# First four chunks of the edge layer's rows held in the summing stage's tile, its mask loaded one stage earlier, edge statistics aggregated in three parts

## The chip, the cores and the metric

The kernel runs on one core of one Trainium2 chip. The metric is the device time of one execution in microseconds. The kernel before took 5912.57 us (median of 3 runs, 5907.83 to 5919.14). The trace comes from one profiled execution, which took 5950.78 us.

## The reference

Two graph layers over N = 12500 nodes with 64 channels and E = 212500 edges sorted by destination:

```
h = relu(layernorm(x))
x = x + segment_max(relu([h[dst], h[src] - h[dst]] @ W1 + b1) @ W2 + b2, dst)   # 0 for nodes without an edge
h = relu(layernorm(x))
e = [h[src], edge_attr] @ W1a + b1a                                             # E x 128
e = relu(bn(e, g1a, be1a)) @ W2a + b2a                                          # bn: mean and variance over all edges
s = segment_sum(e, dst)
x = x + (relu(bn([h, s] @ W1b + b1b, g1b, be1b)) @ W2b + b2b)                   # mean and variance over all nodes
```

The batch norm of the edge layer needs the statistics of all edges before the first relu can be taken; the segment sum comes behind that.

## The kernel before, in words

The kernel is six stages, each with its own tiles and semaphores. At the end of a stage all engines meet at a barrier and the semaphores are cleared (`end_phase`, L163). Edges are padded to 104 chunks of 2048 (CHUNK); a chunk is 4 blocks of 512 (BLK), so there are NBLK = 416 blocks, the last with 20 valid edges. All loops are written out by Python's `pipeline`: for each step it calls each stage function with its lag, so the program of an engine is one straight line, and an engine takes its instructions in that order.

**Stages 1 to 3** (L238 to L890) make indices and masks, the first graph layer, and the table norm_table of the normed nodes. `same_sum` in DRAM (104 x 2048, bfloat16) holds for each edge whether its destination is that of the edge before.

**Stage 4, the gather stage** (L899 to L1095), makes the edge layer's first product and its statistics. For each block k:
- SyncE (`load`, L952) loads 512 rows of edge attributes into one of 8 slots of edge_in; it waits for ScalarE's copy of block k-8.
- GpSimd (`gather`, L974) issues 4 indirect DMAs (L978), which fetch 512 rows of norm_table into one of 8 slots of pairs; it waits for TensorE's turn of block k-8 (semaphore turned). The columns of indices are in node_sums.
- ScalarE copies the edge attributes beside the gathered rows (L1035), TensorE turns the pairs (L991), ScalarE copies them out of PSUM (L1030), TensorE multiplies with W1a (L998); product k waits until VectorE has taken product k-2 from its bank (hid_made).
- VectorE (`finish`, L1076) adds the bias into the tile hid (L1082) and takes bn_stats of the block (L1085): 6 values a block in stats4.
- SyncE (`store`, L961) writes a full chunk, 128 x 2048 float32, 1 MB, to hid_edges in DRAM, five blocks behind its loads on the same queue. hid holds two chunks; VectorE waits for the store of the chunk two before.
- Every fourth block a tile of nodes goes through a product of its own (L1004 to L1057).

After the last block VectorE aggregates the statistics of all 416 blocks in one bn_aggr (L218 in `affine_of_norm`), ScalarE takes the root (L1072), and VectorE makes gain and shift (L219 to L224). SyncE waits for its last stores (L970). Then the barrier.

**Stage 5, the summing stage** (L1101 to L1213): for each chunk SyncE loads the rows back from hid_edges into one of HR = 4 slots of hid5 (`load`, L1127), with the masks' load right behind chunk 0's. Load k waits for the two scans of chunk k-4. ScalarE applies gain, shift and Relu in place, in two halves (L1188). TensorE spreads a row of the mask over all partitions (L1165), VectorE scans (L1215: running sum, reset where the mask is 0), TensorE turns the sums back (L1174), ScalarE copies them out (L1195), and SyncE stores the rows over hid_edges (L1141). On SyncE the order of a step n is store of chunk n-5, load of chunk n, wait for the store of chunk n-8 (L1143). GpSimd gathers each node tile's sums into node_sums (L1151) when enough chunks are out.

**Stage 6** does the node layer and writes the output.

The tile node_sums (12800 values a partition) is borrowed by earlier stages: the first 6760 values hold the normed nodes, the next 1664 the indices, and from `spare_at` on it is free in stage 4.

## Time and profile before

| | us |
|---|---|
| median of the runs | 5912.57 |
| runs, lowest to highest | 5907.83 to 5919.14 |
| profiled execution, whole | 5950.78 |
| its span, first to last instruction | 5949.0 |
| gather stage: first gather issue to last | 2903.3 to 5267.2 |
| summing stage: first instruction to last scan's end | 5295.4 to 5833.5 |
| TensorE, VectorE, ScalarE, GpSimd busy | 2498.3, 2042.3, 1385.9, 3562.3 |

Times inside the execution count from the span's start. Busy time does not hold the issuing of direct DMAs, waits or branches. An entry in brackets behind an instruction is the idle time of its engine just before it and what ended it, as the profile infers it from semaphore events. PEclk is the granted clock of TensorE, 1.00 being 2.4 GHz. DMA share is the mean busy share of 16 DMA engines.

### The profile page before, as it was taken

Reading aid. Unit: us, or ns where it says so; the run is one execution under the profiler, and the core shown is the slowest. Engines: PE = TensorE matmul, PEld = TensorE weight load, DVE = VectorE, ACT = ScalarE, POOL = GpSimd, SP = SyncE. Lnnn points to the kernel's source line nnn. Section 1 sums busy time; section 2 is a strip of 40 time slices with the busy share of each in tenths; the row PEclk is TensorE's granted clock in tenths of the full one; section 3 lists DMA queues with packets and bytes.
Section 4 is the critical chain, followed back from the end, with each engine's and each line's share of the span. In section 5 each row is a group of like instructions: output and inputs, shape, how many; then the busy total and the mean of one; then the engine's idle time right before and its main releaser. Section 6 shows DMA issues by size and latency. Waiting matters only on the chain. (4 is left out here: it accounts for less than half of the span.)

```text
span 5949.0 us, 31647 instructions
## 1 busy us (share of the span) xinstructions
PE 2498.3 (42%) x8675; PEld 1492.5 (25%) x8675; DVE 2042.3 (34%) x2739; ACT 1385.9 (23%) x2486; POOL 3562.3 (60%) x3776
## 2 busy tenths in 40 slices
PE   2114444444434444442144443444344434447766
PEld 1002222222222222221022222222222222225545
DVE  5212222222222222224322222222222222259995
ACT  6101111111111111111011111111111111138884
POOL 5566666666666666666566666666666666621112
PEclk9975556566666666665566665666666566668897
DMA  9512222222222222222233333333333333359993
GB/s 361 151 40 70 69 69 73 66 70 72 69 68 71 70 69 73 66 73 52 51 87 98 87 97 87 97 96 93 94 86 98 87 97 87 97 199 418 424 421 130
DMA packets 351116, 696.71 MB, mean 117 GB/s; under 512 B 133445, under 2 KB 190543, under 8 KB 304247
## 3 DMA queue, kind: packets, MB, share of 16 engines
q1 hardware_dynamic: 204908, 558.27, 25.5%
q0 software_dynamic: 119328, 128.91, 10.8%
q10 hardware_dynamic: 26706, 7.50, 0.6%
q8 instruction: 73, 1.20, 0.1%
q14 instruction: 101, 0.83, 0.0%
HBM read 349.70 MB, written 344.74 MB: 117 GB/s over the span
## 5 line engine op out<-in xcount | busy, mean ns | idle before, releaser
L978 POOL DMA_INDIRECT pairs<-norm_table,node_sums x1664 | 1569.9, 943 | 821.3 <-issue 476.2
L711 POOL DMA_INDIRECT send_in<-send_table,node_sums x1664 | 1569.9, 943 | 786.3 <-issue 481.7
L998 PE MATMUL ps_hid<-pairs_t,w1a 128*128 128x512 f32 x832 | 673.4, 904 | 1152.5 <-issue 664.2
L723 PE MATMUL ps_msg<-hidden,w_twice 128*128 128x512 f32 x416 | 421.6, 1116 | 1343.2 <-ACT hidden L765 863.3
L1082 DVE TENSOR_SCALAR hid<-ps_hid,vec 128x512 f32<-128x512 f32 x416 | 311.7, 749 | 1759.4 <-remote 996.4
L1030 ACT COPY pairs_t<-ps_pairs 128x512 f32<-128x512 f32 x416 | 243.6, 586 | 1610.6 <-DMA recv_edges<-node_sums 1283.3
L788 DVE TENSOR_TENSOR_SCAN filled<-mask,filled,ps_recv 128x512 f32<-128x512 f32 x208 | 266.2, 1280 | 903.1 <-ACT mask L754 731.8
L754 ACT COPY mask<-ps_mask 128x512 f32<-128x512 f32 x208 | 121.7, 585 | 1650.7 <-remote 900.3
L1215 DVE TENSOR_TENSOR_SCAN total<-ps_mask,total,hid 128x1024 f32<-128x1024 f32 x208 | 488.8, 2350 | 49.0 <-PE ps_mask L1165 25.4
L998 PEld LDWEIGHTS ps_hid<-pairs_t,w1a 128*128 128x128 f32 x832 | 179.0, 267 | 1230.1 <-issue 710.6
L780 DVE TENSOR_TENSOR_SCAN maxima<-mask,maxima,ps_msg 128x512 f32<-128x512 f32 x208 | 266.2, 1280 | 590.8 <-PE ps_msg L723 295.5
L991 PE MATMUL ps_pairs<-ident,pairs 128*128 128x128 f32 x1664 | 357.8, 356 | 237.5 <-ACT pairs L1035 145.1
L723 PEld LDWEIGHTS ps_msg<-hidden,w_twice 128*128 128x128 f32 x416 | 101.0, 302 | 1404.3 <-ACT hidden L765 895.0
L991 PEld LDWEIGHTS ps_pairs<-ident,pairs 128*128 128x128 f32 x1664 | 288.4, 190 | 534.0 <-issue 338.0
L1151 POOL DMA_INDIRECT node_sums<-hid_edges,end_idx x100 | 94.3, 943 | 485.6 <-SPq L1136 478.9
L1174 PE MATMUL ps_back<-ident,total 128*128 128x128 f32 x1664 | 273.3, 315 | 159.8 <-DVE total L1215 102.5
L1174 PEld LDWEIGHTS ps_back<-ident,total 128*128 128x128 f32 x1664 | 239.0, 202 | 252.9 <-DVE total L1215 156.8
L1085 DVE BATCH_NORM_STATS2 stats<-hid 128x6 f32<-128x512 f32 x416 | 288.3, 693 | 14.3
L1188 ACT ACTIVATE hid<-hid,shift,gain 128x1024 f32<-128x1024 f32 x208 | 257.9, 1241 | 84.6 <-DMA hid<-hid_edges 84.5
L738 PE MATMUL ps_recv<-ident,recv_in 128*128 128x128 f32 x832 | 207.3, 400 | 147.0 <-DMA mask_in<-same_max 147.0
L765 ACT ACTIVATE hidden<-joined 128x512 f32<-128x512 f32 x208 | 130.8, 629 | 534.2 <-issue 298.1
L731 PEld LDWEIGHTS ps_back<-ident,maxima 128*128 128x128 f32 x832 | 183.7, 229 | 230.7 <-issue 229.8
(174 smaller groups left out, 2958.8 us busy)
## 6 DMA issues: line engine op xcount, KB each, us to landing
hid_edges<-hid SPq DMA_DIRECT2D x104, 1024.0 KB
hid<-hid_edges SPq DMA_DIRECT2D x104, 1024.0 KB
hid_edges<-rows SPq DMA_DIRECT2D x104, 1024.0 KB
recv_edges<-node_sums SPq DMA_DIRECT2D x52, 1024.0 KB
recv_in<-recv_edges SPq DMA_DIRECT2D x208, 256.0 KB
max_edges<-max_rows SPq DMA_DIRECT2D x208, 256.0 KB
edge_in<-in_edge_attr_dram SPq DMA_DIRECT2D x415, 128.0 KB
send_in<-send_table,node_sums POOLq DMA_INDIRECT x1664
```

Of the source, the lines that this page charges most:

```text
L711: pool.indirect_dma_start(out=send_in[:, s, j, t, :], out_offset=None, in_=send_table, in_offset=bass.IndirectOffsetOnAxis(ap=src_cols[:, ...
L723: nc.tensor.matmul(ps_msg[:, :], w2_twice[:, :], hidden[:, s % 2, :], start=True, stop=True).then_inc(msg_done, 1)
L780: nc.vector.tensor_tensor_scan(maxima[:, s % 2, :], mask[:, s % 2, :], ps_msg[:, :], maxima[:, 1 - s % 2, BLK - 1:BLK], ALU.min, ALU.max). ...
L788: nc.vector.tensor_tensor_scan(filled[:, s % 2, :], mask[:, s % 2, :], ps_recv[s % 2][:, :], filled[:, 1 - s % 2, BLK - 1:BLK], ALU.min, A ...
L978: pool.indirect_dma_start(out=pairs[:, s, j, 0:C], out_offset=None, in_=norm_table, in_offset=bass.IndirectOffsetOnAxis(ap=src_cols[:, k, ...
L991: mm = nc.tensor.transpose(ps_pairs[s % 2][:, j::J], pairs[:, s, j, :], ident[:, :])
L998: nc.tensor.matmul(ps_hid[s % 2][:, :], w1a[:, :], pairs_t[:, s % 2, :], start=True, stop=True).then_inc(multiplied, 1)
L1082: nc.vector.tensor_scalar(part, ps_hid[s % 2][:, :], vec[:, 0:1], None, ALU.add).then_inc(hid_made, 1)
L1085: nc.vector.bn_stats(stats[:, bass.ds(k, 1), :].rearrange("p a q -> p (a q)"), part[:, 0:valid]).then_inc(stats_made, 1)
L1174: mm = nc.tensor.transpose(ps_back[h][:, j * P:(j + 1) * P], total[:, s % 2, h * (JS // 2) + j::JS], ident[:, :])
L1188: nc.scalar.activation(part, part, ACT.Relu, bias=shift[:, 0:1], scale=gain[:, 0:1]).then_inc(relu_done, 1)
L1215: nc.vector.tensor_tensor_scan(total[:, s % 2, part], ps_mask[h][:, :], hid[:, s % HR, part], before, ALU.mult, ALU.add).then_inc(sum_done, 1)
```

## The change

Three things change at the seam of stages 4 and 5.

- **Chunks 0 to 3 stay in SBUF.** The summing stage's tile of 4 chunks (hid_in, before: hid5) and its masks (masks5) are made ahead of stage 4. `finish` writes the first 16 blocks straight into hid_in; `store` leaves these 4 chunks out, and in stage 5 `load` begins with chunk 4. The counts of the waits for stores and loads change to match. The staging tile hid of stage 4 is now a view of node_sums from `spare_at` on.
- **The masks' load** (416 KB) is issued by SyncE at the start of stage 4, behind the weights and ahead of the edge attributes; SyncE waits for it at that stage's end, and TensorE's wait for it in stage 5 goes.
- **The statistics are aggregated in three parts.** After block 203 VectorE aggregates blocks 0 to 199, after block 403 blocks 200 to 399. The two results (mean and variance, each with a count of 102400, as the two halves of an entry) are put over the entry of block 399 with a memset, a copy and a tensor_scalar. The last aggregate reads that entry and blocks 400 to 415.

```diff
--- before.py
+++ after.py
@@ -896,13 +896,17 @@
         gain = tensor(keep, "gain", [P, 2])
         shift = tensor(keep, "shift", [P, 2])
         w_sum = tensor(keep, "w_sum", [P, HID])
+        HR = 4
+        hid_in = tensor(keep, "hid_in", [P, HR, CHUNK])
+        masks = tensor(keep, "masks5", [NCO, CO], BF16)
         with ExitStack() as s4:
             U = 8
             H = U // 2
             edge_in = tensor(s4, "edge_in", [P, U, J, C])
             pairs = tensor(s4, "pairs", [P, U, J, 2 * C])
             pairs_t = tensor(s4, "pairs_t", [P, 2, BLK])
-            hid = tensor(s4, "hid", [P, U // 4, 4, BLK])
+            hid = node_sums[:, spare_at:spare_at + U * BLK].rearrange("p (u b c) -> p u b c", b=4, c=BLK)
+            assert spare_at + U * BLK <= NI * HID
             stats = tensor(s4, "stats4", [P, NBLK, 6])
             w1a = tensor(s4, "w1a", [P, HID])
             vec = tensor(s4, "vec4", [P, 3])
@@ -920,6 +924,9 @@
             node_t = tensor(s4, "node_t", [C + 1, 2, P])
             ps_node_t = banks(s4, "ps_node_t", [P, P])
             ps_node_h = banks(s4, "ps_node_h", [P, P])
+            PART = 200
+            parts = tensor(s4, "parts4", [P, 2, 2])
+            assert 2 * PART < NBLK - 8 and LAST_BLK > 2 * PART
             cleared, prep_in, w_turned, w_copied, w_multiplied, w_ready, node_taken, node_turned, node_copied, node_multiplied, node_made = (
                 sem(n + "4") for n in ("cleared", "prep_in", "w_turned", "w_copied", "w_multiplied", "w_ready", "node_taken", "node_turned", "node_copied",
                                        "node_multiplied", "node_made"))
@@ -928,7 +935,7 @@
             stored = [sem(f"stored4_{i}") for i in range(U // 4)]
             w_in, turned, copied, multiplied, hid_made, stats_made, root_ready, root_made = (
                 sem(n + "4") for n in ("w_in", "turned", "copied", "multiplied", "hid_made", "stats_made", "root_ready", "root_made"))
-            edge_copied = sem("edge_copied")
+            edge_copied, masks_in = sem("edge_copied"), sem("masks_in")
             pool_passed, dve_passed = sem("pool_passed4"), sem("dve_passed4")
             block = s4.enter_context(nc.Block())
 
@@ -949,6 +956,8 @@
                     sp.dma_start(b2a_col[:, C:C + 1], b2a.rearrange("(p a) -> p a", a=1)).then_inc(prep_in, 16)
                     sp.dma_start(b1b_col[:, :], b1b.rearrange("(p a) -> p a", a=1)).then_inc(prep_in, 16)
 
+                sp.dma_start(masks[:, :], same_sum.rearrange("(p c) -> p c", c=CO)).then_inc(masks_in, 16)
+
                 def load(r, s):
                     k = r * U + s
                     at_least(sp, edge_copied, k - U + 1)
@@ -959,7 +968,7 @@
                         sp.dma_start(edge_in[:, s, :, :].rearrange("p j c -> p (j c)"), attr_v[:, bass.ds(k, 1), :].rearrange("p a f -> p (a f)")).then_inc(loaded[s], 16)
 
                 def store(r, s):
-                    if s % 4 != 3:
+                    if s % 4 != 3 or (r * U + s) // 4 < HR:
                         return
                     at_least(sp, hid_made, r * U + s + 1)
                     sp.dma_start(hid_v[:, bass.ds(r * (U // 4) + s // 4, 1), :].rearrange("p a f -> p (a f)"),
@@ -967,7 +976,8 @@
 
                 pipeline(sp, NBLK, U, [(0, load), (5, store)])
                 for q in range(U // 4):
-                    sp.wait_ge(stored[q], 16 * (NBLK // U))
+                    sp.wait_ge(stored[q], 16 * (NBLK // U - HR // 2))
+                sp.wait_ge(masks_in, 16)
 
             @block.gpsimd
             def _(pool):
@@ -1076,9 +1086,12 @@
                 def finish(r, s):
                     k = r * U + s
                     at_least(dve, multiplied, k + 1)
-                    if s % 4 == 0:
-                        at_least(dve, stored[s // 4], 16 * r)
-                    part = hid[:, s // 4, s % 4, :]
+                    if k < 4 * HR:
+                        part = hid_in[:, k // 4, k % 4 * BLK:(k % 4 + 1) * BLK]
+                    else:
+                        if s % 4 == 0:
+                            at_least(dve, stored[s // 4], 16 * (r - HR // 2))
+                        part = hid[:, s // 4, s % 4, :]
                     nc.vector.tensor_scalar(part, ps_hid[s % 2][:, :], vec[:, 0:1], None, ALU.add).then_inc(hid_made, 1)
                     at_least_apart(dve, hid_made, k + 1, dve_passed)
                     valid = TAIL if isinstance(k, int) and k == LAST_BLK else BLK
@@ -1089,9 +1102,24 @@
                 dve.wait_ge(w_multiplied, 2)
                 nc.vector.tensor_tensor(w_norm[:, :], ps_node_t[0:C + 1, :], w1b_top[:, :], ALU.add).then_inc(w_ready, 1)
                 dve.wait_ge(w_in, 64)
-                pipeline(dve, NBLK, U, [(0, finish)])
+                part_chain = Chain(dve, sem("part_chain"))
+
+                def gather_part(r, s):
+                    k = r * U + s
+                    if k + 1 not in (PART + 4, 2 * PART + 4):
+                        return
+                    h = k // (2 * PART)
+                    at_least(dve, stats_made, k + 1)
+                    part_chain.link(nc.vector.bn_aggr(parts[:, h, :], stats[:, h * PART:(h + 1) * PART, :].rearrange("p k q -> p (k q)")))
+                    if h == 1:
+                        joint = stats[:, 2 * PART - 1, :].rearrange("p (h q) -> p h q", h=2)
+                        part_chain.inc(nc.vector.memset(joint[:, :, 0], float(PART * BLK)))
+                        part_chain.inc(nc.vector.tensor_copy(joint[:, :, 1], parts[:, :, 0]))
+                        part_chain.link(nc.vector.tensor_scalar(joint[:, :, 2], parts[:, :, 1], float(PART * BLK), None, ALU.mult))
+
+                pipeline(dve, NBLK, U, [(0, finish), (0, gather_part)])
                 dve.wait_ge(stats_made, NBLK)
-                affine_of_norm(Chain(dve, sem("affine4")), root_ready, root_made, stats[:, :, :].rearrange("p k q -> p (k q)"),
+                affine_of_norm(Chain(dve, sem("affine4")), root_ready, root_made, stats[:, 2 * PART - 1:NBLK, :].rearrange("p k q -> p (k q)"),
                                sums, gain[:, 0:1], shift[:, 0:1], vec[:, 1:2], vec[:, 2:3])
 
         end_phase()
@@ -1101,12 +1129,10 @@
         with ExitStack() as s5:
             U = 12
             R = 3
-            HR = 4
             JS = CHUNK // P
             HALF = CHUNK // 2
             CHUNKS = EP // CHUNK
-            hid = tensor(s5, "hid5", [P, HR, CHUNK])
-            masks = tensor(s5, "masks5", [NCO, CO], BF16)
+            hid = hid_in
             row_of = tensor(s5, "row_of", [P, P], BF16)
             total = tensor(s5, "total", [P, 2, CHUNK])
             rows = tensor(s5, "rows5", [P, R, JS * HID])
@@ -1114,8 +1140,8 @@
             ps_back = [banks(s5, f"ps_back5_{b}", [P, HALF]) for b in range(2)]
             loaded = [sem(f"loaded5_{i}") for i in range(HR)]
             stored = [sem(f"stored5_{i}") for i in range(R)]
-            begun, masks_in, mask_spread, relu_done, sum_done, back_turned, rows_made = (
-                sem(n + "5") for n in ("begun", "masks_in", "mask_spread", "relu_done", "sum_done", "back_turned", "rows_made"))
+            begun, mask_spread, relu_done, sum_done, back_turned, rows_made = (
+                sem(n + "5") for n in ("begun", "mask_spread", "relu_done", "sum_done", "back_turned", "rows_made"))
             chunks_out, sums_got, pool_passed = sem("chunks_out"), sem("sums_got"), sem("pool_passed5")
             block = s5.enter_context(nc.Block())
 
@@ -1126,10 +1152,10 @@
 
                 def load(r, s):
                     k = r * U + s
+                    if k < HR:
+                        return
                     at_least(sp, sum_done, 2 * (k - HR + 1))
                     sp.dma_start(hid[:, s % HR, :], hid_v[:, bass.ds(k, 1), :].rearrange("p a f -> p (a f)")).then_inc(loaded[s % HR], 16)
-                    if isinstance(k, int) and k == 0:
-                        sp.dma_start(masks[:, :], same_sum.rearrange("(p c) -> p c", c=CO)).then_inc(masks_in, 16)
 
                 def confirm(r, s):
                     sp.wait_ge(stored[s % R], 16 * (r * (U // R) + s // R + 1))
@@ -1175,7 +1201,6 @@
                     mm.then_inc(back_turned, 1)
 
                 pe.wait_ge(begun, 2)
-                pe.wait_ge(masks_in, 16)
                 pipeline(pe, CHUNKS, U, [(0, lambda r, s: spread(r, s, 0)), (1, lambda r, s: turn_back(r, s, 0)),
                                          (0, lambda r, s: spread(r, s, 1)), (1, lambda r, s: turn_back(r, s, 1))])
 
@@ -1183,7 +1208,7 @@
             def _(act):
                 def relu(r, s, h):
                     if h == 0:
-                        at_least(act, loaded[s % HR], 16 * (r * (U // HR) + s // HR + 1))
+                        at_least(act, loaded[s % HR], 16 * (r * (U // HR) + s // HR))
                     part = hid[:, s % HR, h * HALF:(h + 1) * HALF]
                     nc.scalar.activation(part, part, ACT.Relu, bias=shift[:, 0:1], scale=gain[:, 0:1]).then_inc(relu_done, 1)
 
```

## Rows read from the trace of the kernel before

**Rows 1.** The page, whole span: span, and busy tenths of DMA in 40 slices.

```profile
span 5949.0 us, 31647 instructions
DMA  9512222222222222222233333333333333359993
```

**Rows 2.** Stretches: us, busy of PE, PEld, DVE, ACT, POOL, PEclk, DMA, GB/s.

```profile
5295.00:5305.00 10.00, 1.87 (x4) 0.43 (x4) 1.45 (x3) 2.51 (x3) 0.00 (x0) 0.50 0.86 301
5305.00:5315.00 10.00, 6.48 (x31) 4.52 (x32) 9.16 (x5) 7.67 (x7) 0.00 (x0) 0.66 0.73 290
...
5695.00:5745.00 50.00, 33.21 (x196) 23.77 (x197) 45.76 (x21) 40.53 (x39) 9.08 (x10) 0.93 1.01 420
```

**Rows 3.** VectorE's timeline at the seam: start us, us, instruction [idle before].

```profile
5281.53 11.42 DVE L218 BATCH_NORM_AGGREGATE sums<-stats 128x2 f32<-128x2496 f32 x1
...
5294.06 0.16 DVE L224 TENSOR_TENSOR shift<-vec,sums 128x1 f32<-128x1 f32 x1
...
5295.47 0.23 DVE L1203 CAST row_of<-ident 128x128 bf16<-128x128 f32 x1
5303.77 7.32 DVE L1215 TENSOR_TENSOR_SCAN total<-ps_mask,total,hid 128x1024 f32<-128x1024 f32 x3 [8.07 <-PE ps_mask L1165]
```

**Rows 4.** Timeline of ScalarE in the summing stage's start.

```profile
5304.86 1.24 ACT L1188 ACTIVATE hid<-hid,shift,gain 128x1024 f32<-128x1024 f32 x1 [1.89 <-DMA hid<-hid_edges]
```

**Rows 5.** Timeline of SyncE's queue at the seam.

```profile
5273.36 8.28 SPq L965 DMA_DIRECT2D hid_edges<-hid  x2
5295.40 0.32 SPq L1130 DMA_DIRECT2D hid<-hid_edges  x1
5295.77 0.40 SPq L1132 DMA_DIRECT2D masks<-same_sum  x1
```

**Rows 6.** Waits of SyncE's queue at the seam: us in total, times, longest.

```profile
SPq L899 <- PEq L899: 9.3, 1, 9.3
SPq L970 <- DMA hid_edges<-hid: 3.5, 1, 3.5
```

**Rows 7.** Both aggregates (L218): count, ns min/median/max, first, last start, shapes.

```profile
L218 DVE BATCH_NORM_AGGREGATE sums<-stats x2: 1239/6330/11421, 5281.5 to 5898.5; 128x2 f32<-128x2496 f32 x1, 128x2 f32<-128x240 f32 x1
```

**Rows 8.** Timeline of TensorE at the seam.

```profile
5302.66 1.87 PE L1165 MATMUL ps_mask<-masks,row_of 104*128 104x512 bf16 x4 [22.47 <-DMA masks<-same_sum]
```

**Rows 9.** Timeline of all engines, summing stage's start: SyncE's loads and stores.

```profile
5296.22 12.74 SPq L1130 DMA_DIRECT2D hid<-hid_edges  x4
...
5313.75 0.32 SPq L1141 DMA_DIRECT2D hid_edges<-rows  x1
...
5314.12 0.43 SPq L1130 DMA_DIRECT2D hid<-hid_edges  x1
```

**Rows 10.** Waits of GpSimd in the gather stage: us in total, times, longest.

```profile
POOL pairs L978 <- DMA recv_edges<-node_sums: 295.0, 91, 8.2
...
POOL pairs L978 <- PE ps_pairs L991: 23.8, 14, 5.2
```

**Rows 11.** Timeline of VectorE in the gather stage, blocks 203, 204, 404.

```profile
4108.53 0.75 DVE L1082 TENSOR_SCALAR hid<-ps_hid,vec 128x512 f32<-128x512 f32 x1 [11.15 <-PE ps_hid L998]
...
4113.55 0.75 DVE L1082 TENSOR_SCALAR hid<-ps_hid,vec 128x512 f32<-128x512 f32 x1 [3.54 <-remote]
...
5244.32 0.75 DVE L1082 TENSOR_SCALAR hid<-ps_hid,vec 128x512 f32<-128x512 f32 x1 [10.75 <-PE ps_hid L998]
```

**Rows 12.** Timeline of stage 3: VectorE and GpSimd side by side.

```profile
2784.04 0.83 DVE L883 TENSOR_TENSOR nodes<-nodes,with_mid 128x640 f32<-128x640 f32 x1
2784.27 1.41 POOL L844 DMA_INDIRECT max_in<-max_edges,node_idx  x1 [0.31 <-issue]
```

**Rows 13.** All gather issues (L978): count, ns min/median/max, first, last start.

```profile
L978 POOL DMA_INDIRECT pairs<-norm_table,node_sums x1664: 938/944/957, 2903.3 to 5267.2; - x185
```

**Rows 14.** Windows of L978 alone, in tenths: GpSimd busy us (issues).

```profile
3139.00:3376.00 237.00, 158.90 (x169) 0.64 0.31 90
...
5031.00:5267.00 236.00, 155.65 (x165) 0.62 0.31 90
```

## The prediction

> **What bounds the kernel now.** The page comes first: span and the slices of DMA [rows 1]. For most of the span the DMA engines are a quarter to a third busy; only the summing stage (L1101) fills them. The change touches the gather stage (L899, issues from 2903 to 5268 us) and the summing stage. The second view is the stretches around the seam between the two [rows 2]: DMA share 0.86 and 0.73 in its first 20 us, 1.01 once it runs. The reader is to see that the summing stage is held by transfers in its body, but by something else at its start. The third view is VectorE's timeline over the seam [rows 3]: one aggregate of 11.42 us, the norm's last steps, the next stage's first instructions at 5295.47, and then nothing until the first scan at 5303.77. ScalarE's and SyncE's timelines [rows 4, 5], SyncE's own waits [rows 6], the aggregate's two sizes [rows 7] and TensorE's first mask products [rows 8] tell what ends that time.
>
> **The seam, first part: the aggregate.** It runs at 5281.53, when the last statistics are there, and takes 11.42 us for 2496 values; the output layer's takes 1.24 for 240 [rows 7]. A line through the two is (11.421 - 1.239) / 2256 = 4.51 ns a value and 0.16 us fixed. The new last aggregate reads entries 399 to 415, 17 of 6 values, so 102: 0.46 + 0.16 = 0.62 us. VectorE saves 10.8 us. From the aggregate's end (5292.95) to shift (5294.06 + 0.16) it is 1.27 us, unchanged; VectorE would be through at 5281.53 + 0.62 + 1.27 = 5283.4.
>
> That isn't all gained, since something else is late next. SyncE issues the last chunk's store by 5273.36 + 8.28 = 5281.64 [rows 5] and waits 3.5 us for it (L970), up to 5285.1; then it waits 9.3 us at the stage's end (L899) for the others [rows 6], up to 5294.4, just behind shift. The last store isn't one of the four that go, and its issue hangs on the same last block. So SyncE's 9.3 us are what the seam gains; the other 1.5 us of the 10.8 go into the wait for the store. Bounds: 10.8, if the store should land by 5283.4, and 8.3, if it landed 1 us later than now. I take 9.3, as it is measured.
>
> **The seam, second part: the summing stage's start.** Now SyncE issues the first load at 5295.40 and the masks at 5295.77, and the first scan begins at 5303.77, 8.30 us after VectorE's first instruction. TensorE begins its mask products at 5302.66, having waited for the masks [rows 8]; the first scan follows 1.11 us behind. Afterwards rows and masks lie in SBUF. What is left: the cast into row_of (0.23 us) and TensorE's 1.11 us behind it, about 1.4 with the hand-over; beside it the first Relu half, 1.24 us a piece [rows 4]. The longer is 1.4, so 8.3 - 1.4 = 6.9 us go. Bounds: 7.0, if the first products run faster (the granted clock is 0.50 there, the 1.2 GHz level) and the Relu half becomes the longer, and 5.9, if an engine that now hides its entry into the stage behind the load comes 1 us later.
>
> **The body of the summing stage.** Four loads of 1.05 MB and one of masks (0.43 MB), at 420 GB/s [rows 2] worth 11.0 us, are gone from it. I give them nothing beyond the 6.9. The loads are bound to the scans: the load of chunk 4 waits for chunk 0's two scans, and load 5 stands behind store 0 in SyncE's program. In the trace the fifth load is out by 5296.22 + 12.74 = 5308.96, store 0 at 5313.75, load 5 at 5314.12 [rows 9]: 5.2, 10.0 and 10.4 us behind the first scan. These distances stay. By then the first four loads have long landed (0.73 share, not 1.01), so the transfers enter their filled state with the same backlog, and 104 stores and 100 loads follow either way. The body moves as a block.
>
> **The gather stage.** Its pace is GpSimd's issue with waits in between: 295.0 + 23.8 = 318.8 us in 105 waits [rows 10] (the releaser that the first row names is not of this stage; by the code it is the ring of eight blocks, gather k waiting for turn k-8).
> - The two part aggregates of 1200 values: 5.41 + 0.16 = 5.57 us each, and three small instructions of two values, each priced by the 0.15 to 0.16 of [rows 3], 0.5 us in all. They sit behind blocks 203 and 403. There VectorE now idles: block 203 begins at 4108.53 and takes 1.44 (0.75 and, by the page, 0.69), up to 4110.0, and the next begins at 4113.55; behind block 403 the idle is 10.75 us [rows 11]. The first then starts block 204 some 2 us late. TensorE's product k needs only block k-2 off its bank, so one late block passes nothing on. Cost 0; without that cover 2 x 5.57 = 11.1 us, if each microsecond came out as a late turn and so as a wait of GpSimd.
> - The four stores that go: at 420 GB/s 2.5 us each, 10.0 us. As the transfers are a third busy there, I take 0; a gain of 10.0 is the other end. SyncE's loads no longer stand behind them for 16 blocks, so they come singly instead of in fours.
> - The masks' load is one issue of 0.40 us [rows 5] ahead of the edge loads on SyncE's queue and 0.43 MB, 1.0 us; behind it stand the first eight edge loads, and behind these ScalarE's copies. GpSimd's gathers do not wait for it and have eight blocks to fill. 0, at most 1.4 against. The added wait for it is SyncE's last of that stage, with nothing queued behind.
> - The staging ring's new place and the changed counts of the stores' waits keep every instruction. 0.
>
> A rule of the Trainium skill bears on the aggregates. The row first: beside tensor_tensor with two SBUF inputs (L883) a GpSimd gather issue took 1.41 us [rows 12]; beside the gather stage's tensor_scalar and statistics all 1664 took 938 to 957 ns [rows 13]. "SBUF — State Buffer", section "Who interferes with whom", states that a VectorE instruction with at most one SBUF input, outside the two-port modes, leaves GpSimd alone, whereas copies and tensor_scalar from SBUF can shut it out for their length. By it the aggregates cost GpSimd nothing and two of the small ones 0.3 us (an estimate); by the worst row it would be the 11.1 of above.
>
> **Sum.** 9.3 + 6.9 = 16.2 us. The profiled execution took 5950.8 us (span 5949.0 and 1.8 around it), so 5934.6 in its own terms. The median of the runs, 5912.57, is 38.2 us below it; both terms are single waits at one seam, so I take them whole: 5912.57 - 16.2 = 5896.4.
>
> **The rivals.**
> 1. The transfers' bytes decide. Then the 11.0 us of the removed loads count in place of the 6.9: 9.3 + 11.0 = 20.3, 5892.3 us. For it: share 1.01 in the body. Against: the loads can't start earlier against the scans [rows 9].
> 2. The gathers are freed by the missing stores, 10.0 us more: 5886.4. For it: both use the same DMA engines. Against: the share of a third, and only 16 of 416 blocks. "DMA: Bandwidth & Descriptors", section "Queues, rings and completion order", states that each DMA engine goes round the queues that have work; by it a gather behind a 1 MB store waits for some of its pieces, which is how this rival would come about.
> 3. The aggregates fall where blocks come close together. VectorE is then late for two or three blocks, turns are late, and GpSimd waits: 16.2 - 11.1 = 5.1 gained, 5907.5. For it: GpSimd's waits are all for the ring, so a late turn has no cover of its own. Against: the idle stretches [rows 11], though the rhythm may put them elsewhere.
> 4. The gather stage finds a worse rhythm: slower. Its place is GpSimd's ring wait: without the first stores SyncE's loads come one by one, the blocks enter the ring in another order of early and late, and this carries on since each gather waits for the turn of eight blocks before. The 105 waits have a mean of 3.04 us and reach 8.2. From 3.19 us on (16.2 more) the gain is gone, at 3.31 it is 12 us slower; I price it at 3.32, 30 us more waiting, which gives 5926. For it: the tenths of this stage hold 165 to 169 issues [rows 14], so the pace does vary. Against: all of it at the slowest tenth's pace would be 1664 / 165 x 236 - 2364 = 16 us (2364 being the stage's time by [rows 13]), which only cancels the gain.
>
> **How the numbers follow.** Forecast 0.60, rivals 0.08, 0.08, 0.12 and 0.12. About 0.2%, 12 us, is what a measurement of this kernel can tell from no change; that puts the bound of faster at 5900.7. The forecast's own range is 5889 to 5904 (bounds of the terms and the runs' spread of 11 us), of which a twelfth, 0.05, lies beyond that bound. Faster: 0.55 + 0.16 = 0.71; within: 0.05 + 0.12 = 0.17; slower: 0.12. The range reaches to rivals 2 and 3, 5883 to 5909, and leaves rival 4 and a little more out.
>
> **What would show it.** In the changed profile: the last aggregate of the gather stage at some 0.6 us on 128x102, two of some 5.6 us on 128x1200 at a third to a half and near the end of that stage; SyncE's wait for the last store as the last event ahead of the seam, with its wait at L899's counterpart near 0; the first scan 1.4 us behind the stage's first instruction; fifth load, store 0 and next load again 5, 10 and 10.4 us behind it; body as long as before. GpSimd's ring waits near 319 us would confirm the 0 of the gather stage. I am wrong if these differ by over 10 us, or if the body shortens by the bytes.

## The result, and the profile after

The changed kernel takes 5897.4 us in the median of 13 runs (5888.9 to 5900.3); the kernel before, run beside it, 5910.8 (13 runs, 5905.1 to 5919.1). The ratio is 0.9976 with an interval of 0.9968 to 0.9985, which makes 14.2 us less, between 8.9 and 18.9 (the two medians alone lie 13.4 apart). The forecast was 16.2 less.

The two profiled executions are not to be subtracted whole. Their spans, 5949.0 [rows 1] and 5896.6 us, lie 52.4 apart: of this 25.1 is there ahead of the first gather of the gather stage (2903.3 and 2878.2), in stages that the change doesn't touch, and 11.9 in the gather stage, which varies as much from one execution to another (the experiments come back to it). What belongs to the change is read at the seam. This is VectorE's timeline there after the change (start, us, line, operation, output and input; in brackets the idle time before and what ended it), to be held against [rows 3]:

```profile
5244.36 0.18 DVE L1098 BATCH_NORM_STATS2 stats<-node_sums 128x6 f32<-128x20 f32 x1
5244.58 0.62 DVE L218 BATCH_NORM_AGGREGATE sums<-stats 128x2 f32<-128x102 f32 x1
5246.30 0.16 DVE L224 TENSOR_TENSOR shift<-vec,sums 128x1 f32<-128x1 f32 x1
5249.43 0.23 DVE L1228 CAST row_of<-ident 128x128 bf16<-128x128 f32 x1 [2.97 <-PEq L167]
5250.85 7.32 DVE L1240 TENSOR_TENSOR_SCAN total<-ps_mask,total,hid_in 128x1024 f32<-128x1024 f32 x3 [1.19 <-PE ps_mask L1191]
```

Three distances are to be read off. The aggregate fell from 11.42 to 0.62 us. From the last statistics' end to the summing stage's first instruction it was 13.97 us and is 4.89. From that instruction to the first scan it was 8.30 and is 1.42; the scan no longer waits for a load but for TensorE's first mask product, 1.19 us. The seam is 9.1 + 6.9 = 16.0 us shorter, by both steps of the forecast.

SyncE's waits around the seam (what it waited for, us in total, times, longest), against [rows 6]:

```profile
SPq L980 <- DMA hid_edges<-node_sums: 3.5, 1, 3.5
SPq L902 <- PEq L902: 0.2, 1, 0.2
```

The wait for the last store is as long as before, 3.5 us, and the wait for the other engines behind it, L899 before and L902 now, went from 9.3 to 0.2. So SyncE, behind that store, is now the last to reach the end of the stage. That is the change of bound that the forecast named: with the aggregate out of the way, the last chunk's store decides.

The body of the summing stage, first scan to last, took 527.4 us and takes 528.4. SyncE's timeline shows how its first transfers stand to the first scan at 5250.85, against [rows 9]:

```profile
5255.71 0.32 SPq L1158 DMA_DIRECT2D hid_in<-hid_edges  x1
5261.03 0.32 SPq L1167 DMA_DIRECT2D hid_edges<-rows  x1
5261.40 0.42 SPq L1158 DMA_DIRECT2D hid_in<-hid_edges  x1
```

Load 4 is out 5.2 us behind it (5255.71 + 0.32), store 0 and load 5 go 10.2 and 10.6 us behind it; before it was 5.2, 10.0 and 10.4. The body did move as a block. In its stretches (busy us and instructions of PE, PEld, DVE, ACT, POOL; PEclk, DMA share, GB/s) the first 10 us are nearly empty of transfers, and later it is as full as before [rows 2]:

```profile
5249.00:5259.00 10.00, 6.18 (x19) 3.28 (x20) 7.67 (x6) 7.02 (x7) 0.00 (x0) 0.50 0.22 72
5259.00:5269.00 10.00, 7.51 (x41) 5.64 (x41) 9.35 (x5) 8.44 (x9) 0.00 (x0) 0.84 0.80 298
5589.00:5689.00 100.00, 74.36 (x393) 55.64 (x391) 91.79 (x40) 84.37 (x79) 17.14 (x19) 0.84 1.01 421
```

The part aggregates took 5.57 us, as worked out. The first of them, in VectorE's timeline, did not fall into an idle stretch as in [rows 11], but behind blocks that came close together, and the next block stood right behind it:

```profile
4067.58 0.69 DVE L1098 BATCH_NORM_STATS2 stats<-node_sums 128x6 f32<-128x512 f32 x1
4068.31 5.57 DVE L1113 BATCH_NORM_AGGREGATE parts<-stats 128x2 f32<-128x1200 f32 x1
4073.92 0.75 DVE L1095 TENSOR_SCALAR node_sums<-ps_hid,vec 128x512 f32<-128x512 f32 x1
```

GpSimd's waits in the gather stage are not longer for it: 269.6 + 27.2 = 296.8 us, against 318.8 [rows 10] (us in total, times, longest).

```profile
POOL pairs L988 <- DMA recv_edges<-node_sums: 269.6, 86, 5.6
POOL pairs L988 <- PE ps_pairs L1001: 27.2, 17, 8.7
```

Left open by this are: whether the two terms of the seam are separate, whether the 0 for the gather stage holds or is a sum of gains and losses, and why the body didn't care for 11 us of transfers though they fill it.

### The profile page after: what moved, and what is told of

It is laid out like the page before. It is cut to its first block and busy times, and to the rows that moved or that the text cites. A ratio compares the mean times of both kernels' runs of the same rounds, so it can differ in the third digit from the quotient of the medians.

```text
span 5896.6 us, 31639 instructions
## 1 busy us (share of the span) xinstructions
PE 2541.1 (43%) x8675; PEld 1528.1 (26%) x8675; DVE 2040.9 (35%) x2744; ACT 1391.6 (24%) x2486; POOL 3565.5 (60%) x3776
## 5 line engine op out<-in xcount | busy, mean ns | idle before, releaser
L1008 PE MATMUL ps_hid<-pairs_t,w1a 128*128 128x512 f32 x832 | 685.7, 919 | 1202.9 <-issue 640.5
L1095 DVE TENSOR_SCALAR node_sums<-ps_hid,vec 128x512 f32<-128x512 f32 x400 | 299.4, 749 | 1643.1 <-remote 817.7
L1240 DVE TENSOR_TENSOR_SCAN total<-ps_mask,total,hid_in 128x1024 f32<-128x1024 f32 x208 | 488.8, 2350 | 43.1 <-PE ps_mask L1191 21.5
L1200 PE MATMUL ps_back<-ident,total 128*128 128x128 f32 x1664 | 294.7, 334 | 136.1 <-DVE total L1240 136.1
L1200 PEld LDWEIGHTS ps_back<-ident,total 128*128 128x128 f32 x1664 | 264.7, 205 | 220.6 <-DVE total L1240 188.5
L1098 DVE BATCH_NORM_STATS2 stats<-node_sums 128x6 f32<-128x512 f32 (+1 forms) x400 | 277.2, 693 | 13.8
L1213 ACT ACTIVATE hid_in<-hid_in,shift,gain 128x1024 f32<-128x1024 f32 x208 | 257.8, 1241 | 58.2 <-DMA hid_in<-hid_edges 54.1
```

What stands on the lines that cost most here:

```text
L1008: nc.tensor.matmul(ps_hid[s % 2][:, :], w1a[:, :], pairs_t[:, s % 2, :], start=True, stop=True).then_inc(multiplied, 1)
L1095: nc.vector.tensor_scalar(part, ps_hid[s % 2][:, :], vec[:, 0:1], None, ALU.add).then_inc(hid_made, 1)
L1098: nc.vector.bn_stats(stats[:, bass.ds(k, 1), :].rearrange("p a q -> p (a q)"), part[:, 0:valid]).then_inc(stats_made, 1)
L1200: mm = nc.tensor.transpose(ps_back[h][:, j * P:(j + 1) * P], total[:, s % 2, h * (JS // 2) + j::JS], ident[:, :])
L1213: nc.scalar.activation(part, part, ACT.Relu, bias=shift[:, 0:1], scale=gain[:, 0:1]).then_inc(relu_done, 1)
L1240: nc.vector.tensor_tensor_scan(total[:, s % 2, part], ps_mask[h][:, :], hid[:, s % HR, part], before, ALU.mult, ALU.add).then_inc(sum_done, 1)
```

## The experiments

The theory: two waits at the seam, worth 9.3 and 6.9 us, and nothing elsewhere. The rivals are those of the prediction: bytes, stores, aggregates, rhythm. Times of a run are given as the ratio to the kernel before on the same chip, with its interval; 0.001 is 5.9 us. "Seam" is from the last statistics' end to the first scan, 22.3 us before and 6.3 after; "body" from the first scan to the last.

**The aggregates alone.** The kernel before with the three parts and nothing else:

```
-                pipeline(dve, NBLK, U, [(0, finish)])
+                ...                                   # PART, parts and gather_part as in the change
+                pipeline(dve, NBLK, U, [(0, finish), (0, gather_part)])
                 ...
-                affine_of_norm(..., stats[:, :, :].rearrange("p k q -> p (k q)"),
+                affine_of_norm(..., stats[:, 2 * PART - 1:NBLK, :].rearrange("p k q -> p (k q)"),
```

> The kernel before with the three-part aggregate alone; the four chunks are stored and loaded again and the masks come in the summing stage. Theory (two separate waits at the seam): the stage's end then hangs on SyncE's last store, so 9.1 us go and not 10.8; from the end of the last statistics to the first scan it is 22.3 us in the trace before, then 13.2; time about 9 us below the kernel before (ratio 0.9985). Rival (the aggregates get in the gather stage's way, 11.1 us): no gain, 0 to -2 us.

Measured: 0.9977 (0.9968 to 0.9986, 13.7 us). Seam 4.83 + 8.36 = 13.2 us. SyncE's two waits are 3.5 and 0.2 as after the whole change.

**Rows and masks alone.** The changed kernel with one aggregate over all 2496 values:

```
-                pipeline(dve, NBLK, U, [(0, finish), (0, gather_part)])
+                pipeline(dve, NBLK, U, [(0, finish)])
                 ...                                   # PART, parts and gather_part are gone
-                affine_of_norm(..., stats[:, 2 * PART - 1:NBLK, :].rearrange("p k q -> p (k q)"),
+                affine_of_norm(..., stats[:, :, :].rearrange("p k q -> p (k q)"),
```

> The changed kernel with the one aggregate of all 416 blocks at the end again; chunks 0 to 3 and the masks stay. Theory: from the end of the last statistics to the first scan 22.3 - 6.9 = 15.4 us, and the time about 7 us below the kernel before (0.9988). Rival that the transfers' bytes decide: 11 us below and a body of the summing stage shorter by 4 us. Rival that the missing stores free the gathers: 17 us below.

Measured: 0.9985 (0.9976 to 0.9994, 8.9 us). Seam 13.97 + 1.42 = 15.4 us.

The two halves take 22.3 - 13.2 = 9.1 and 22.3 - 15.4 = 6.9 us off the seam, together the 16.0 of both: the terms are separate and add up. The times do not contradict this but could not have shown it: 13.7 and 8.9 us are each uncertain by 5, and their sum of 22.6 lies above the 14.2 of the whole.

**The masks alone.** The kernel before with the masks' load in the gather stage, all rows still loaded:

```
+                sp.dma_start(masks[:, :], same_sum.rearrange("(p c) -> p c", c=CO)).then_inc(masks_in, 16)   # stage 4
                 ...
-                    if isinstance(k, int) and k == 0:
-                        sp.dma_start(masks[:, :], ...).then_inc(masks_in, 16)                                 # stage 5
```

> The kernel before with the masks' load alone moved into the gather stage. Theory (rows and masks each gate the first scan, the masks 2 us later): the first Relu still waits for chunk 0's load and the first scan begins about 6.5 us after the summing stage's first instruction, in place of 8.3; from the end of the last statistics to the first scan 20.5 us; time 2 us below the kernel before, within what can be told from no change. Rival (the masks alone are the wait, as the wait view names them): first scan after 1.4 us, 7 us gained.

Measured: 1.0000 (0.9991 to 1.0009). Seam 20.2 us, 2.1 less, too little for the time to show. Two lines of the timeline at the first scan of this kernel:

```profile
5293.02 6.15 ACT L1188 ACTIVATE hid<-hid,shift,gain 128x1024 f32<-128x1024 f32 x5 [6.84 <-DMA hid<-hid_edges]
...
5294.40 7.32 DVE L1215 TENSOR_TENSOR_SCAN total<-ps_mask,total,hid 128x1024 f32<-128x1024 f32 x3 [5.96 <-ACT hid L1188]
```

The wait for the masks is gone and one for the Relu of the first load stands in its place, 5.96 us long. Of the 6.9 us only 2.1 come with the masks alone; the other 4.8 need the rows as well. The rows without the masks were not run; that TensorE would then still wait for the masks' load is read from [rows 8].

**The stores back.** The changed kernel, but the first four chunks, though they stay in SBUF, are stored to DRAM as well:

```
-                    if s % 4 != 3 or (r * U + s) // 4 < HR:
+                    if s % 4 != 3:
                         return
                     ...
+                    held = hid_in[:, c, :] if c < HR else hid[:, s // 4, :, :].rearrange("p b q -> p (b q)")
                     ...                               # the waits count these stores again
```

> The changed kernel, but chunks 0 to 3 are also stored to DRAM in the gather stage as before, which nothing reads. Theory (the four stores cost the gathers nothing): as the changed kernel, 13 to 16 us below the kernel before (0.9976). Rival (missing stores free the gathers): up to 10 us less gain, 3 to 6 us below.

Measured: 0.9979 (0.9970 to 0.9988). Seam 6.3, GpSimd's ring waits 277.5 + 32.3 = 309.8 us. From the first gather's issue to the last one's it is 2359.4 us; in the other profiled executions with the four stores it is 2359.0 to 2363.9, in those without 2346.0 to 2365.2. So the missing stores free nothing for the gathers: rival 2 falls, and the rule that the prediction named beside it (the Trainium skill, "DMA: Bandwidth & Descriptors", section "Queues, rings and completion order", each DMA engine goes round the queues that have work) costs the gathers' issue nothing here; single pieces were not looked at. The 296.8 us of waits and the 2346.0 us of the changed kernel's own profile were a chance of that execution: six others that run the same instructions there have 306 to 319 us and 2356.6 to 2365.2.

**24 more aggregates.** The changed kernel with a spare aggregate of 1200 values behind every eighth block from 211 to 395:

```
+                    if k % 8 == 3 and PART + 4 < k < 2 * PART:
+                        part_chain.link(nc.vector.bn_aggr(spare_part[:, :], stats[:, 0:PART, :].rearrange("p k q -> p (k q)")))
```

> The changed kernel with 24 more aggregates of 1200 values in the gather stage, one in every ring of eight blocks between blocks 211 and 395; their results are not used. 24 x 5.57 = 134 us more work on VectorE. Theory (VectorE's idle time and the two banks hide an aggregate): within 10 us of the changed kernel, GpSimd's ring waits of the gather stage below 340 us. Rival (each aggregate comes out as a late turn): up to 134 us slower than the changed kernel, 120 us slower than the kernel before, with the ring waits up by as much.

Measured: 0.9974 (0.9965 to 0.9984). The group of the spare aggregates (busy us and mean ns, then idle time before them):

```profile
L1111 DVE BATCH_NORM_AGGREGATE spare_part<-stats 128x2 f32<-128x1200 f32 x24 | 133.3, 5554 | 0.0
```

A stretch of 1100 us that holds them, and then the like stretch of the changed kernel:

```profile
4080.00:5180.00 1100.00, 465.96 (x1303) 250.18 (x1304) 411.78 (x412) 202.16 (x532) 732.98 (x776) 0.63 0.31 93
```

```profile
4070.00:5170.00 1100.00, 473.51 (x1308) 251.64 (x1308) 281.94 (x389) 200.50 (x532) 735.83 (x781) 0.62 0.33 93
```

VectorE is busy 129.8 us longer (411.78 against 281.94), and GpSimd issues as many gathers in the same time (776 and 781 instructions). Its ring waits are 289.2 + 20.4 = 309.6 us, the last gather is issued 2356.9 us after the first. 12 times the change's own cost was hidden, wherever in the rhythm the aggregates fell, so rival 3 falls: a single late block does not carry on into GpSimd's waits.

All 1664 of GpSimd's issues in this run, those beside the aggregates among them, took 938 to 961 ns, as without them (938 to 957 before [rows 13], 938 to 961 after the change). With this the rule that the prediction drew from "SBUF — State Buffer", section "Who interferes with whom", of the Trainium skill agrees: a VectorE instruction with one SBUF input, outside the two-port modes, leaves GpSimd alone.

**The bytes back.** The changed kernel with four loads of a chunk each at the start of the summing stage, into the place of the staging ring, which nobody reads:

```
+                for n in range(HR):
+                    sp.dma_start(node_sums[:, n * CHUNK:(n + 1) * CHUNK], hid_v[:, HR + n:HR + n + 1, :].rearrange("p a f -> p (a f)")).then_inc(extra_in, 16)
```

> The changed kernel with four loads of 1 MB added at the start of the summing stage, into a part of node_sums that is free by then and that the gathers write over later; nothing reads them. The bytes that the change took out are back, at the place where the kernel before had them. Theory (the body is bound to the scans, and the transfers have room ahead of the filled state): first scan again 1.4 us after the stage's first instruction, body (first to last scan) 527 to 530 us, time as the changed kernel within 2 us (0.9976 against the kernel before). Rival (the bytes decide): body 10 us longer, time 10 us above the changed kernel (0.9993).

Measured: 0.9974 (0.9965 to 0.9983). Seam 6.3 us, body 528.9. SyncE issues the loads, and the stretch behind shows their transfers:

```profile
5282.28 2.03 SPq L1173 DMA_DIRECT2D node_sums<-hid_edges  x4
```

```profile
5283.00:5293.00 10.00, 6.89 (x25) 4.17 (x23) 8.51 (x4) 7.22 (x7) 0.00 (x0) 0.50 0.97 391
```

The share of the first 10 us is 0.97 instead of 0.22, and nothing is later for it. What the change gained there was not the bytes: rival 1 falls.

**The loads taken out.** A harder test of why bytes don't count. The changed kernel without the 100 loads of the summing stage; ScalarE takes whatever lies in the slot, once the two scans of four chunks before are done. The loads are the part of the computation left out.

```
-                pipeline(sp, CHUNKS, U, [(5, store), (0, load), (8, confirm)])
+                pipeline(sp, CHUNKS, U, [(5, store), (8, confirm)])
-                        at_least(act, loaded[s % HR], 16 * (r * (U // HR) + s // HR))
+                        at_least(act, sum_done, 2 * (r * U + s - HR + 1))
```

> The changed kernel without the 100 loads of the summing stage: every chunk from 4 on works on what lies in its slot, and ScalarE waits for the scans of four chunks before instead. Half of the stage's bytes are gone. Theory (the body is held by transfers): the body shortens from 528 us to between 495 (208 scans of 2.35 and some gaps) and 515. Rival (VectorE and TensorE hold the body, and the transfers only look full): it stays at 525 to 528, and the removed bytes of the change could not have brought anything in any order.

Measured, in one execution: body 528.1 us. In the kernels with the same summing stage as the changed one it is 527.2 to 529.5. A stretch of this kernel:

```profile
5395.00:5495.00 100.00, 73.53 (x388) 55.62 (x389) 91.80 (x40) 82.08 (x79) 17.03 (x18) 0.83 0.54 214
```

Half the transfers are gone, 0.54 against 1.01, and VectorE is busy 91.80 us of 100, as with them (91.79). So the sentence of the prediction that transfers hold the body is wrong. What does hold it stands in the scans' idle time, here of the changed kernel and then of this one (us, times):

```profile
  PE ps_mask L1191: 21.5, 48
```

```profile
  PE ps_mask L1191: 21.8, 49
```

208 scans of 2.350 us each are run, and ahead of 48 of them VectorE waits for the mask's product, 21.5 us in all (1.19 of it ahead of the first scan). Within a row of scans one follows the other after 0.13 us (four take 9.80). The bare row, 207 steps of 2.35 + 0.13, would be 514. The 47 waits of 0.43 us behind the first scan stand where 0.13 would, which adds 14: 528.

The timeline of the changed kernel shows where the 0.43 us come from, in order of start, with the scan that ended up waiting. Its stretches follow: ahead of this place, at it, and at the next turns.

```profile
5495.00 1.97 PE L1200 MATMUL ps_back<-ident,total 128*128 128x128 f32 x8 [1.88 <-DVE total L1240]
5496.77 1.06 PE L1191 MATMUL ps_mask<-masks,row_of 104*128 104x512 bf16 x2
...
5497.86 9.80 DVE L1240 TENSOR_TENSOR_SCAN total<-ps_mask,total,hid_in 128x1024 f32<-128x1024 f32 x4 [0.43 <-PE ps_mask L1191]
```

```profile
5488.50:5493.50 5.00, 3.85 (x25) 2.52 (x24) 4.73 (x3) 4.77 (x6) 0.94 (x1) 1.00 1.02 428
5495.00:5497.80 2.80, 2.80 (x11) 2.25 (x12) 2.35 (x1) 1.79 (x2) 0.94 (x1) 0.50 1.00 402
5500.20:5502.80 2.60, 2.53 (x19) 2.20 (x20) 2.36 (x2) 2.33 (x3) 0.94 (x1) 1.00 1.01 425
```

TensorE stood still for 1.88 us, until a scan gave it eight pieces to turn. Then its granted clock was 0.50, the level of 1.2 GHz; ahead of the idle time and again at the next turns it was 1.00, the level of 2.4 GHz. At the lower level the turns took 1.97 us (1.17 at the upper one, behind an idle time of 0.78), and the mask products 1.06 (0.60). These stand on its queue behind the turns, and the next scan needs them. At the upper level they would be 0.8 + 0.46 = 1.26 us earlier and in time. No run kept the order and changed the clock, but at other places of the same trace order and idle time are the same and the clock stays at its upper level for longer:

```profile
5305.82 1.17 PE L1200 MATMUL ps_back<-ident,total 128*128 128x128 f32 x8 [1.88 <-DVE total L1240]
5306.83 0.61 PE L1191 MATMUL ps_mask<-masks,row_of 104*128 104x512 bf16 x2
```

```profile
5268.65 44.56 DVE L1240 TENSOR_TENSOR_SCAN total<-ps_mask,total,hid_in 128x1024 f32<-128x1024 f32 x18 [0.25 <-PE ps_mask L1191]
```

```profile
5305.80:5307.30 1.50, 1.48 (x11) 1.31 (x12) 1.40 (x1) 0.87 (x1) 0.01 (x1) 0.99 1.01 426
```

These 18 scans follow one another bare, though four times within them TensorE stood still for 1.88 us. The turns behind took 1.62, 1.35, 1.17 and 1.17 us there, and no scan waited; behind turns of 1.79 us a scan waited 0.25, behind 1.97 us 0.43. So it is the turns' and masks' length at the granted clock that makes a scan wait.

**The mask products ahead of the turns.** If that is what holds the body, issuing both mask halves of a chunk ahead of both its turns should bring it to some 508 us. (This and the next two runs are built on the kernel with the store awaited later, the last experiment below, whose body is 528.2.)

```
-  [(0, lambda r, s: spread(r, s, 0)), (1, lambda r, s: turn_back(r, s, 0)), (0, lambda r, s: spread(r, s, 1)), (1, lambda r, s: turn_back(r, s, 1))]
+  [(0, lambda r, s: spread(r, s, 0)), (0, lambda r, s: spread(r, s, 1)), (1, lambda r, s: turn_back(r, s, 0)), (1, lambda r, s: turn_back(r, s, 1))]
```

> The kernel with the last store awaited later (e7_last_store_later), and in the summing stage TensorE's order within a step changed: both mask halves, then both halves of the turn back, where before each mask half stood behind a turn. New theory after the run without loads (the body is held by VectorE's scans, 208 at some 2.44 us, and by the mask half that comes 0.43 us late after some 48 of them, as it stands behind eight turns): the late halves of the old place go, and the body falls from 528 towards 208 x 2.44 = 508 us, unless the first mask half of the next chunk, now behind sixteen turns, is late in turn (some 1.1 us each at the lower clock level). Rival (the body is held by something else): 528 us as before.

Measured: 0.9973 (0.9964 to 0.9982); body 526.6 us. Hardly anything was gained, against the expectation (528.2 without the new order). The scans' idle time in this kernel:

```profile
  ACT hid_in L1215: 15.6, 47
...
  PE ps_mask L1193: 1.2, 1
```

One of ScalarE's waits (us in total, times, longest), and a stretch:

```profile
ACT hid_in L1215 <- DMA hid_in<-hid_edges: 92.1, 97, 2.3
```

```profile
5490.00:5590.00 100.00, 65.94 (x393) 44.26 (x394) 91.18 (x40) 81.19 (x78) 17.03 (x18) 0.98 1.01 424
```

The mask's waits are gone, but for the first scan's. In their place VectorE waits 47 times for ScalarE's Relu, and ScalarE 97 times for the load: now the transfers do decide. TensorE no longer stands still for long, and the granted clock of the stretch is 0.98. In the changed kernel ScalarE waited for loads too (54.1 us in 80 waits), but nobody waited for ScalarE.

**The turns a chunk later.** Another order that takes the mask out from behind the turns: the second half's turn goes one chunk later, right behind the first mask product.

```
-  (1, lambda r, s: turn_back(r, s, 0)), (0, lambda r, s: spread(r, s, 1)), (1, lambda r, s: turn_back(r, s, 1))
+  (2, lambda r, s: turn_back(r, s, 1)), (0, lambda r, s: spread(r, s, 1)), (1, lambda r, s: turn_back(r, s, 0))
```

> As e11_masks_first, with another order: first mask half, second half of the turn back of two chunks before, second mask half, first half of the turn back of the chunk before. Each mask half then stands ahead of the turns that are released with it. New theory: the mask halves are no longer late, but the scan of a chunk's first half must wait until the second half of the turn of two chunks before has read the tile: 0.6 + 1.2 us behind its release at the higher clock level, 3.0 at the lower, against a scan of 2.44. Body 508 to 530 us, shorter if the clock level stays up. Rival: 528 us as before.

Measured: 0.9977 (0.9968 to 0.9986); body 528.0. Here the scans wait 25 times for a turn (13.0 us) and 10 times for the Relu (5.2 us). A miss too; a third wait takes the place.

**Both taken away.** Mask products first, and no loads (again these are left out of the computation):

```
-                pipeline(sp, CHUNKS, U, [(5, store), (0, load), (8, confirm)])     # on the kernel with the mask products first
+                pipeline(sp, CHUNKS, U, [(5, store), (8, confirm)])
-                        at_least(act, loaded[s % HR], 16 * (r * (U // HR) + s // HR))
+                        at_least(act, sum_done, 2 * (r * U + s - HR + 1))
```

> e11_masks_first without the 100 loads of the summing stage, as in e8_no_loads: both suspected limits are off at once. Theory (two limits within 2 us of each other: TensorE's order, 528 us, and the transfers, 527): with both away the body falls to 505 to 515 us, 208 scans at 2.44 and little else. Rival (a third thing holds it, such as ScalarE with its four instructions a chunk): 525 us or more.

Measured, in one execution: body 514.4 us. The scans' idle time, and a stretch:

```profile
  PE ps_mask L1193: 1.2, 1
```

```profile
5400.00:5500.00 100.00, 73.69 (x401) 56.34 (x401) 94.67 (x41) 83.85 (x81) 17.91 (x19) 0.84 0.56 225
```

The scans now follow one another bare. The body has two limits within some 2 us, as far apart as bodies of one and the same stage can lie: the mask behind the turns (528.1 without loads) and the transfers (526.6 without the mask's wait). Only where both go does it drop, by 14 us, to VectorE's own 514. The granted clock is 0.84 as in the changed kernel, so the faster body doesn't come from a higher clock.

**The last store awaited later.** The profile after names what is late at the seam, so this run tries to beat both kernels: the store of the last chunk gets a semaphore of its own, which isn't cleared between the stages, and SyncE waits for it in the summing stage, ahead of its first load, instead of at the barrier.

```
+            last_out = nc.alloc_semaphore("last_out")
-                                 ...).then_inc(stored[s // 4], 16)
+                                 ...).then_inc(last_out if r * U + s == NBLK - 1 else stored[s // 4], 16)
-                    sp.wait_ge(stored[q], 16 * (NBLK // U - HR // 2))
+                    sp.wait_ge(stored[q], 16 * (NBLK // U - HR // 2 - q))
+                sp.wait_ge(last_out, 16)          # stage 5, ahead of its pipeline
```

> The changed kernel, but SyncE waits for the last chunk's store not at the gather stage's end but first thing in the summing stage, ahead of its first load. Theory (the store's wait is what is late last at the seam): the stage's end then hangs on VectorE's shift, and from the end of the last statistics to the summing stage's first instruction it is 3.1 us in place of 4.85; first scan 1.4 us later; time 1.7 us below the changed kernel (0.9974 against the kernel before). Rival (something else holds the barrier): 4.85 as before.

Measured: 0.9968 (0.9956 to 0.9980), 5921.2 us against 5940.0 on its chip. SyncE's wait at the barrier, and VectorE's timeline over it:

```profile
SPq L902 <- PEq L902: 1.9, 1, 1.9
```

```profile
5267.44 0.16 DVE L224 TENSOR_TENSOR shift<-vec,sums 128x1 f32<-128x1 f32 x1
5269.00 0.06 DVE L1229 MEMSET total<- 128x1 f32 x1 [1.40 <-PEq L167]
```

SyncE waits for the others again, and the stage begins 1.4 us behind the shift instead of 2.97. Seam 4.7 us, 1.5 less than after the change. By its trace this is the shortest seam (the kernels with the mask products first and the turns later, built on it, have the same); in time it can't be told from the changed kernel, as its interval holds that one's ratio.

## Why the prediction came out as it did, step by step

- **The aggregate.** Worked out at 0.62, 5.57 and 5.57 us from the line through the two sizes of [rows 7]; measured 0.62, 5.57 and 5.57. The gain was put at SyncE's 9.3 us of waiting and not at VectorE's 10.8, as the store would be late next. It is; 9.1 came out. The term is 0.2 us too large, since SyncE still waits 0.2 us at the barrier behind its store. The run that awaits the store later returns 1.5 us, just what the prediction put into that wait.
- **The summing stage's start.** 6.9 us forecast, 6.9 measured, by the cast and TensorE's first products as forecast (1.42 against 1.4). That the masks alone are not enough is shown by the run with them alone (2.1 us); that the rows alone would not be either is only read from [rows 8].
- **The gather stage.** 0 forecast. Shown by putting back the stores and by adding 24 aggregates, each without effect on the time. The cover named for the first part aggregate, an idle stretch behind block 203, was not there in the new execution; what held was the other reason, that one late block passes nothing on: through it and the 18 us behind it GpSimd issued a gather every 1.25 us, and its next wait for the ring, 4.95 us, is like the last one ahead of it, 4.51. The forecast that ring waits near 319 us would confirm the 0 met 297 to 319 over the executions with the same gather stage: one execution's sum of waits moves by some 20 us, so it could not have confirmed a 0 within 10.
- **The body.** 0 forecast, and it is as long as before within 1 us. The first reason, that the first transfers keep their distances to the first scan, holds. The other, given where the bound was named, failed: "the summing stage is held by transfers in its body". It was read from the share of 1.01, and taking half the transfers out changed nothing. The scans and the mask's wait hold it, with the transfers 2 us behind. Were the sentence true, the 11 us of loads should have shortened the body: it spoke for rival 1 and against the 0, which rested on the distances alone, and the scans' idle time in the trace of before would have spoken against it ahead of the result. There the mask's wait (us, times; the 8.07 of [rows 3] among them) is far above the one that hangs on the loads by way of the Relu:

```profile
  PE ps_mask L1165: 25.4, 45
  ACT hid L1188: 2.9, 13
```

- **The sum.** 16.2 forecast, 16.0 at the seam of the trace, 14.2 (8.9 to 18.9) in the times. The difference is within what the times can tell, and no run assigns it to anything. That the median of 5897.4 lies 1.0 from the forecast of 5896.4 is partly luck: the kernel before also came out 1.8 below the 5912.57 from which the forecast was counted down.
- **The rivals.** 1, 2 and 3 were each tested by a run of their own and fell. Rival 4, a worse rhythm, didn't come about: from the first gather's issue to the last statistics it took 2378 us before, 2366 in the profile after, and 2375 to 2381 in the six further kernels that run the same instructions there.

## What to carry to other kernels

A wait at a barrier is priced by the engine that would be last next, not by the work removed: 10.8 us of aggregate were worth 9.1, and the rest came back only with the store's wait moved. A DMA share of 1.01 says that transfers are dense, not that they bind; what binds stands in the idle time of the engine whose work sets the pace (here the scans' 21.5 us for the mask), and two limits that lie 2 us apart show only when both are taken away. An engine that idles between the blocks of a stage took in 133 us of extra work whole, so a cost there is tested by multiplying it, and a seam of 16 us is read from the trace, where executions differ by 25 us in stages that are the same.

## What was unexpected of the hardware

With half its transfers gone the summing stage ran at the same pace to 1 us (528.1), though the DMA share was 1.01 with them. After 1.88 us of standing still TensorE was at one place granted 0.50 in the 2.8 us behind, and a scan came to wait; at another, after the same 1.88 us, it was granted 0.99 for 1.5 us, and none did. And between two profiled executions stages that no edit touched differed by 25 us, more than the whole change.
